# Experts 4 to 7 of a routed feed-forward layer computed on their kept tokens alone

### Which function is being tuned?

```python
x = x + attention0(layernorm(x), ctx)          # x: (16, 128, 128), 2048 tokens of 128
x = x + moe(layernorm(x), Wr, W1, W2)
x = x + attention1(layernorm(x), ctx)          # keys and values from ctx only
x = x + ffn(layernorm(x))

def moe(x, Wr, W1, W2):                        # 8 experts, hidden width 512, top 2
    probs = softmax(x @ Wr)
    topk_probs, topk_experts = top_k(probs, 2)
    cap = 640                                  # ceil(2048 * 2 * 1.25 / 8)
    for e in range(8):
        g_masked = where(token chose e, its gate, -inf)
        vals, idx = top_k(g_masked, cap)       # at most 640 tokens are kept
        g = where(isfinite(vals), vals, 0)
        y = y.at[idx].add(g[:, None] * (relu(x[idx] @ W1[e]) @ W2[e]))
```

### Which lines change?

Experts 0 to 3 still run on all tokens, experts 4 to 7 on 640 slots each. The rank of every kept token within its expert is turned into a row number of a table `xe` in HBM; a choice that belongs to experts 0 to 3, or wasn't kept, gets a number that is out of bounds for the store. 32 indirect DMAs of GpSimd (16 tiles, two choices) store the normalised tokens to these rows. Each of the experts 4 to 7 loads its 640 rows, transposes them, splits them into high and low parts (ScalarE, VectorE), and works in parts of 384 and 256 slots. Its outputs go to a second table `ye`. When all are stored, 32 indirect DMAs gather two rows for every token, and VectorE adds them to `x_all`, scaled. Groups 0 and 1 are gathered and added ahead of attention 1, groups 2 and 3 within it. In experts 2 and 3 VectorE does the scaled add alone, in place of GpSimd's add. The table `xe` is cleared during attention 0, and the normalised tokens are kept in a tile of their own that shares its memory with the mask.

The diff, cut to its core:

```diff
+            def store_rows(s):
+                sp.wait_ge(y_used[s % 2], 2 * TG + s // 2 + 1)
+                g = s % 2
+                sp.dma_start(rows(ye, s // 2, g), ytmp[g][:, 0:PARTS[g].stop - PARTS[g].start, :]).then_inc(y_stored[g], 16)
...
+            load_rows(0)
+            sp.wait_ge(m_down[1], 8)
+            load_expert(5, 1)
+            load_rows(1)
+            for j in range(SPARSE):
+                store_rows(2 * j)
+                if j < 2:
+                    sp.wait_ge(m_down[1], 2 * TG + j + 1)
+                    load_expert(6 + j, j)
+                    load_rows(j + 2)
+                store_rows(2 * j + 1)
...
+            def gather(tg):
+                for b in range(TT * tg, TT * tg + TT):
+                    for n in range(2):
+                        nc.gpsimd.indirect_dma_start(out=y_early[n][:, b, :], out_offset=None, in_=ye,
+                                                     in_offset=bass.IndirectOffsetOnAxis(ap=index[:, n, b:b + 1], axis=0),
+                                                     bounds_check=ROWS, oob_is_err=False).then_inc(gathered[tg], 16)
...
+            pool.wait_ge(cleared, 16 * (SPARSE + 1))
+            pool.wait_ge(slot_ready, 1)
+            for b in range(B):
+                for n in range(2):
+                    nc.gpsimd.indirect_dma_start(out=xe, out_offset=bass.IndirectOffsetOnAxis(ap=index[:, n, b:b + 1], axis=0),
+                                                 in_=tokens[:, b, :], in_offset=None, bounds_check=ROWS - 1, oob_is_err=False).then_inc(scattered, 16)
...
+            for n in range(TG):
+                for part in range(2):
+                    normalised_values(n, part)
+
             for p in range(2):
...
+                pool.wait_ge(y_stored[p], 16 * SPARSE)
+            gather(0)
+            gather(1)
+            queries(1, 0)
+            gather(2)
             attention(1)
...
+            relu(1, 0)
+            relu(1, 1)
+            slots()
+            add_early(0)
+            add_early(1)
+            add_gated(0)
+            for s in range(2, 2 * TG):
+                relu(1, s)
+                if s == TG + 2:
+                    low_weights(4)
+                add_gated(s - 1)
+            add_gated(2 * TG - 1)
+            low_weights(5)
+            rest_of_rows(0)
...
+            combined(0)
             group_rstd(0)
...
+            low_queries(1, 0)
+            combined(1)
             group_rstd(1)
...
+            def up_rows(s):
...
+                for k in range(KT):
+                    pe.wait_ge(m_relu[k], DENSE + s)
+                    high, low = (a[p][:, k * P:(k + 1) * P] for a in (w1h, w1l))
+                    T.matmul(bank[4 + k][:, 0:w], high, high_rows(j, g), start=True, stop=False)
+                    T.matmul(bank[4 + k][:, 0:w], high, low_rows(j, g), start=False, stop=False)
+                    T.matmul(bank[4 + k][:, 0:w], low, high_rows(j, g), start=False, stop=True).then_inc(m_up[k], 1)
...
+            turn_rows(0)
+            up_rows(0)
+            for s in range(2 * SPARSE):
+                if s % 2 == 0 and s // 2 + 1 < SPARSE:
+                    turn_rows(s // 2 + 1)
+                if s + 1 < 2 * SPARSE:
+                    up_rows(s + 1)
+                down_rows(s)
             turn_queries(1, 0)
```

More of the change, by code:

```diff
@@ L39, with build @@
 DIGITS = 15
-def build(nc, t, kx, qx, out):
+SPARSE = 4
+ROWS = SPARSE * CAP
+CW = CAP // P
+def build(nc, t, kx, qx, xe, ye, out):
     with ExitStack() as ctx:
@@ L129, in build @@
         gateT = pT[:, 1, 0, :]
+        slotT = pT[:, 1, 1, :]
+        slot = sb("slot", [P, B, SPARSE])
+        index = sb("index", [P, 2, B], I32)
+        share = sb("share", [P, 2, B])
         cmpT = [pT[:, 2, n, :] for n in range(3)]
@@ L170, in build @@
         cap_in, cap_turned = sem("cap_in"), sem("cap_turned")
[L171 to L174, removed]
+        cap_cmp, cap_cnt, cap_thr = (sem(f"cap_{n}") for n in ("cmp", "cnt", "thr"))
+        slot_ready, scattered, cleared = (sem(n) for n in ("slot_ready", "scattered", "cleared"))
+        rows_in = [sem(f"rows_in{p}") for p in range(2)]
+        rows_turned, rows_high, rows_low, zeroed, c_stat = (sem(n) for n in ("rows_turned", "rows_high", "rows_low", "zeroed", "c_stat"))
+        y_stored = [sem(f"y_stored{p}") for p in range(2)]
+        gathered = [sem(f"gathered{n}") for n in range(TG)]
+        kept_in, kept_turned = sem("kept_in"), sem("kept_turned")
+        x_split = sem("x_split")
         w_round, w_split = ([sem(f"w_{n}{p}") for p in range(2)] for n in ("round", "split"))
@@ L328, in attention @@
                         late_loads()
+                    if l == 0 and i == 4:
+                        sp.wait_ge(zeroed, 1)
+                        zeros = hid[0][:, :, :].rearrange("p k t -> p (k t)")
+                        for j in range(SPARSE):
+                            sp.dma_start(rows(xe, j).rearrange("p c d -> p (c d)"), zeros[:, 0:CW * D]).then_inc(cleared, 16)
+                        sp.dma_start(ye[ROWS:ROWS + P, :], zeros[:, 0:D]).then_inc(cleared, 16)
                     if l == 0 and i in (3, 5):
@@ L336, in _, with load_rows @@
             attention(0)
[L337 to L340, removed]
+            def load_rows(j):
+                if j == 0:
+                    sp.wait_ge(scattered, 16 * 2 * B)
+                    sp.wait_ge(x_split, TG)
+                elif j > 1:
+                    sp.wait_ge(rows_turned, j - 1)
+                sp.dma_start(loaded(j), rows(xe, j).rearrange("p c d -> p (c d)")).then_inc(rows_in[j % 2], 16)
+            def store_rows(s):
+                sp.wait_ge(y_used[s % 2], 2 * TG + s // 2 + 1)
+                g = s % 2
+                sp.dma_start(rows(ye, s // 2, g), ytmp[g][:, 0:PARTS[g].stop - PARTS[g].start, :]).then_inc(y_stored[g], 16)
+            for e in range(2, 5):
+                sp.wait_ge(m_down[1], 2 * e - 2)
+                load_expert(e, e % 2)
+            load_rows(0)
+            sp.wait_ge(m_down[1], 8)
+            load_expert(5, 1)
+            load_rows(1)
+            for j in range(SPARSE):
+                store_rows(2 * j)
[4 more added lines that the diff above has]
+                store_rows(2 * j + 1)
             attention(1)
@@ L492, in attention @@
                     values(i + 2)
+                    if l == 0 and i == 2:
+                        pool.wait_ge(k_stored[0], 96)
+                        nc.gpsimd.memset(hid[0][:, :, :].rearrange("p k t -> p (k t)")[:, 0:CW * D], 0.0).then_inc(zeroed, 1)
                     if i in (1, 5):
@@ L536, in _ @@
             split_expert(1, 0)
-            for p in range(2):
[L539 to L573, removed]
@@ L746, in relu, with round_weights @@
                     nc.scalar.activation(hid[s % 2][:, k, :], bank[4 + k][:, :], ACT.Relu).then_inc(m_relu[k], 1)
[L748 to L752, removed]
+            def round_weights(e, ups):
+                act.wait_ge(ld_e[e % 2], 32 * (e // 2) + 32)
+                act.wait_ge(m_up[KT - 1], ups)
+                nc.scalar.copy(w1h[e % 2][:, :], w1b[e % 2][:, :]).then_inc(w_round[e % 2], 1)
@@ new lines, in round_rows, with keep_rows @@
+            def round_rows(j):
+                act.wait_ge(rows_turned, j + 1)
+                act.wait_ge(m_up[KT - 1], (DENSE - 2, DENSE, DENSE + 2, DENSE + 4)[j])
+                for g in range(2):
+                    nc.scalar.copy(high_rows(j, g), bank[2 + g][:, 0:columns(g).stop - columns(g).start]).then_inc(rows_high, 1)
+            def keep_rows(s):
+                g = s % 2
+                act.wait_ge(m_down[g], 2 * TG + s // 2 + 1)
+                if s > 1:
+                    act.wait_ge(y_stored[g], 16 * (s // 2))
+                n = PARTS[g].stop - PARTS[g].start
+                nc.scalar.copy(ytmp[g][:, 0:n, :], bank[g][:, 0:n * D].rearrange("p (c d) -> p c d", c=n)).then_inc(y_used[g], 1)
@@ new lines, in _ @@
+            for s in range(2 * TG):
+                relu(1, s)
+                if s == TG + 1:
+                    round_weights(4, DENSE - TG)
+            round_weights(5, DENSE)
+            round_rows(0)
+            for s in range(2 * SPARSE):
+                j, g = s // 2, s % 2
+                act.wait_ge(m_down[g], 2 * TG + j)
+                for k in range(2):
+                    act.wait_ge(m_up[k], DENSE + s + 1)
+                    w = columns(g).stop - columns(g).start
+                    nc.scalar.activation(hid[g][:, k, 0:w], bank[4 + k][:, 0:w], ACT.Relu).then_inc(m_relu[k], 1)
+                if s in (3, 5):
+                    round_weights(5 + s // 2, DENSE + s - 1)
+                if g == 0 and j + 1 < SPARSE:
+                    round_rows(j + 1)
+                if s:
+                    keep_rows(s - 1)
@@ L852, in _ @@
                 V.memset(desc[:, e:e + 1], float(E - e))
+            for e in range(SPARSE):
+                V.memset(offset[:, e:e + 1], float(e * CAP))
```

(129 more changed lines are left out.)

146 lines of the change are left out of this document (82 added, 64 removed).

### What did one profiled run look like?

One profiled execution on the slowest core, in us unless ns is written; L12 is line 12 of the kernel. 1 busy time (PEld: TensorE's weight loads), 2 busy tenths in 40 slices (PEclk: granted clock), 3 DMA queues, 4 the chain that ended last, 5 costly groups with the idle time before them and its releaser, 6 DMA issues.

```text
span 526.4 us, 10257 instructions
## 1 busy us (share of the span) xinstructions
PE 456.9 (87%) x3829; PEld 352.5 (67%) x3829; DVE 278.0 (53%) x804; ACT 190.6 (36%) x380; POOL 190.6 (36%) x323
## 2 busy tenths in 40 slices
PE   1577989899989999799999999999469788887897
PEld 0343656566658988699999999998436555554476
DVE  3616657666624667733333333336765777864471
ACT  1334443545454444211111111113033546655632
POOL 8913113126323501092241133674801142525220
PEclk9879999999989999999999999999755999988899
DMA  8573877341000010101010103000414344300002
GB/s 252 136 243 83 212 245 187 92 89 29 17 2 1 1 41 1 41 2 33 8 42 0 40 0 82 1 1 1 120 61 90 92 101 112 82 15 2 0 21 61
DMA packets 37293, 34.70 MB, mean 66 GB/s; under 512 B 18176, under 2 KB 29056, under 8 KB 37248
## 3 DMA queue, kind: packets, MB, share of 16 engines
q1 hardware_dynamic: 35136, 33.05, 23.6%
q10 hardware_dynamic: 2112, 1.05, 0.7%
HBM read 20.85 MB, written 13.24 MB: 65 GB/s over the span
## 4 chain that ended last, share of the span: by engine, by line
PE 70%; DVE 13%; issue 6%; ACT 6%; POOL 2%; DMA 2%; SPq 0%; DVEq 0%; ACTq 0%; POOLq 0%
PE bank L1386 21%; PE bank L1284 8%; PE bank L1235 6%; PE bank L1380 5%; PE bank L1382 5%; PE bank L1381 5%; ACT pT L666 5%; PE bank L1253 4%; PE bank L1259 3%; PE bank L1234 3%; DVE negmax L911 2%; DMA ctxT<-in_ctxT 2%; PE bank L1266 2%; PE bank L1504 2%; PE bank L1311 2%
## 5 line engine op out<-in xcount | busy, mean ns | idle before, releaser
L1386 PEld LDWEIGHTS bank<-w2b,hid 128*128 128x128 f32 x1024 | 119.9, 192 | 2.6 <-issue 0.5
L1386 PE MATMUL bank<-w2b,hid 128*128 128x128 f32 x1024 | 121.5, 276 | 0.0
L911 DVE TENSOR_REDUCE negmax<-bank 128x4 fp32r<-128x480 f32 x128 | 83.6, 657 | 60.9 <-PE bank L1235 60.2
L666 ACT ACTIVATE pT<-bank 120x512 f32<-120x512 f32 x128 | 67.0, 598 | 23.4 <-PE bank L1259 14.5
L1235 PE MATMUL bank<-kd,qs 128*128 128x480 f32 x128 | 69.3, 545 | 6.0 <-DVE negmax L911 3.6
L746 ACT ACTIVATE hid<-bank 128x512 f32<-128x512 f32 x48 | 28.6, 598 | 112.9 <-PE bank L1382 111.2
L1284 PE MATMUL bank<-pT,vb 120*18 120x128 f32 x1024 | 44.6, 296 | 17.0 <-ACT pT L666 16.8
L564 POOL TENSOR_TENSOR x_all<-x_all,ytmp 128x512 f32<-128x512 f32 x24 | 30.9, 1289 | 73.4 <-DVE ytmp L1067 67.5
L1380 PE MATMUL bank<-xh,w1h 128*128 128x512 f32 x128 | 54.6, 426 | 1.5 <-DVE hid L1061 1.5
L1067 DVE TENSOR_TENSOR ytmp<-bank,gate 128x512 f32<-128x512 f32 x24 | 16.6, 692 | 64.9 <-PE bank L1386 64.9
L1382 PE MATMUL bank<-xh,w1l 128*128 128x512 f32 x128 | 50.8, 397 | 0.0
(11 more groups left out here) (196 smaller groups left out, 690.9 us busy)
## 6 DMA issues: line engine op xcount, KB each, us to landing
qs<-qx SPq DMA_DIRECT2D x32, 192.0 KB
kd<-kx SPq DMA_DIRECT2D x128, 45.0 KB
qx<-qh SPq DMA_DIRECT2D x16, 256.0 KB, 3.0
kx<-hid SPq DMA_DIRECT2D x3, 720.0 KB, 6.7
qx<-ql SPq DMA_DIRECT2D x8, 256.0 KB, 3.8
w1b<-in_w SPq DMA_DIRECT2D x8, 256.0 KB, 2.7
w2b<-in_w SPq DMA_DIRECT2D x8, 256.0 KB, 3.6
kx<-yo_all SPq DMA_DIRECT2D x2, 960.0 KB, 8.5
```

The costliest lines, as they stand in the source:

```text
L666: nc.scalar.activation(pT[0:S2, j, :, :], ST[j][0:S2, :].rearrange("k (g q) -> k g q", g=G), ACT.Exp, scale=SCALE).then_inc(a["probs"], 1)
L911: V.tensor_reduce(negmax[:, g, :, MAXROW], SQ[(5 * b + g) % 2][:, 0:J * S2].rearrange("p (j k) -> p j k", j=J), X, ALU.max, negate=True).t ...
L1386: last = T.matmul(bank[s % 2][:, b * D:(b + 1) * D], hid[s % 2][:, k, b * P:(b + 1) * P], w2b[s // TG][:, k, :], start=(k == 0), stop=(k = ...
```

### How long did it take before?

| | |
|---|---|
| median of three runs | 526.33 us (524.88 to 537.63) |
| profiled execution, its own time | 528.08 us |
| span of the profiled execution | 526.4 us |
| mean granted TensorE clock | 0.944 |
| TensorE matmul busy (PE) | 456.9 us, 87% |
| TensorE weight load busy (PEld) | 352.5 us, 67% |
| VectorE busy (DVE) | 278.0 us, 53% |
| ScalarE busy (ACT) | 190.6 us, 36% |
| GpSimd busy (POOL) | 190.6 us, 36% |
| chain that ended last | PE 70%, DVE 13%, issue 6%, ACT 6%, POOL 2%, DMA 2% |

### Faster or slower?

The kernel now needs 2.4% more time.

The changed kernel took 538.54 us (median of three runs, 537.84 to 546.86) against 526.33 us. The ratio is 1.024, with a 95% interval of 1.017 to 1.031; measured a second time it was 1.016 (1.005 to 1.027). The change makes the kernel 1.6 to 2.4% slower. The forecast was 512 us. In ratios, executions with disturbed clocks are left out.

The account below looks back on a forecast made before the run. The prediction took TensorE alone to bound experts 4 to 7. From 526 us it took 58 off, then added 8 for VectorE work and first rows, 31 for the passage and 5 for attention 1: 512 us, range 495 to 532.

Parts of the forecast that it names:

- the size of the gain: Experts 4 to 7: 101.3 us of TensorE work becomes about 43 us with transposes and waits, removing 58 us.
- The matmuls of experts 4 to 7 bound the kernel there: Experts 4 to 7: TensorE alone bounds them at full clock; the matmuls fall from 101.3 to 31.7 us on 640 slots.
- Slot numbers, early adds and the first rows: Around the experts: VectorE's slot numbers and early adds expose some 5 us ahead of a ReLU; first rows cost 3 us.
- the 32 indirect stores hide beside experts 2 and 3: Experts 2 and 3: the 32 stores should pass beside them, in about 45 us.
- The passage becomes serial: Last matmul to attention 1: copy, store, gathers, landing and queries run serially, 43 us, 31 us more than before.
- The price of an indirect gather: Passage to attention 1: assumed 1.2 us each on GpSimd, so 16 gathers take 19 us.
- Adds, gathers and clock in attention 1: Attention 1: adds, statistics and gathers inside it, and a lower clock after the idle passage, cost about 5 us.
- The strongest way to the other side: GpSimd takes 2 us per indirect DMA: gathers add 13 us, stores outlast experts 2 and 3 by about 15; 540 us.

### Why was the prediction wrong?

The forecast was 512 us, 14 us faster, within 495 to 532; measured was 538.54 us, 12 us slower.

**The step that failed** is the size of the gain: experts 4 to 7 were to take 43 us in place of 101.3 us and took 54.6 us in place of 102.9 us, so 48.3 us went instead of 58. Two smaller terms failed with it: 5 us were put down for attention 1 and what follows, which cost 11.3 us, and nothing for attention 0, where 4.9 us came on top.

**The main cause of the measured outcome.** The experts became 45 us shorter, and 34 us of that were lost at once between the last expert and attention 1, as every token now needs the outputs of all experts from HBM before its queries can start. From the last W2 matmul to the first maxima of attention 1 the kernel before took 11.7 us and the changed one 45.8 us. When the adds and gathers of the first two token groups were left out, so that their queries could be prepared beside the experts again, this passage took 19.6 us and the kernel fell to 0.964 of the time before, 27 to 31 us under the change. The rest of the gain, and 9 us more, went in attention 1 (+11.3 us), in attention 0 (+4.9 us) and in experts 0 to 3 (+4.7 us).

Point by point:

- *The matmuls of experts 4 to 7 bound the kernel there, and on 640 slots 58 us go.* That they bound it was right. The size was 10 us too large: with the wait for the first rows counted apart, as in the forecast, the four experts took 54.6 us where 43 us were forecast (and 102.9 us before, not 101.3 us), so 48.3 us went. The forecast had 36 us of work for TensorE (matmuls and transposes) and 7 us of waits. In the trace TensorE waited for 12.1 us and was busy for 42.5 us. Two things were missing. The allowance was for short ReLU and copy steps and not for a load: the rows of experts 6 and 7 were requested after a wait for the end of experts 4 and 5, and TensorE stood 4.8 and 4.7 us for them. And there was no term for the clock: it fell to 0.50 behind such waits, and its mean over the phase was 0.81, where it had been 1.00 before. With these two loads issued early and nothing else changed, the phase took 44.4 us, with TensorE busy for 38.1 us at a mean clock of 0.88.
- *Slot numbers, early adds and the first rows cost 8 us, and the 32 indirect stores hide beside experts 2 and 3.* Right in size: experts 0 to 3 became 4.7 us longer and the first rows came 2.8 us late. The stores took 1.28 us each, and GpSimd had issued the last at 277.1 us, ahead of the last dense matmul at 279.4 us. But the first rows could be requested only when the last store had landed, at 279.03 us, so of the stores 2.8 us did not hide.
- *The passage becomes serial and costs 31 us more.* That it becomes serial was right, and the size is near, 34.1 us, with some luck. The price of an indirect gather was assumed at 1.2 us, with no row behind it, and was 1.30 us. The forecast put 16 gathers and 2 us of landing ahead of the queries' rows, and nothing for adds and statistics. In the trace the first rows waited for 8 gathers (10.2 us), their landing (3.1 us), and 6.4 us of adds and statistics; by chance this is only 1.0 us less than GpSimd needed to its 16th gather. The forecast also ended the new passage at the first scores and the old one at the first maxima, which came 3.5 us behind the scores (384.43 - 380.88). From the normalised rows to the first maxima it is 22.2 us before and 22.1 us after, and with that in place of 18.6 us the forecast passage would have been 46 us, where 45.8 us were measured. With plain loads in place of the gathers the passage was still 31.6 us. So 14 us of the 34 hang on the indirect form, and 20 us on the dependence itself: store, landing, adds and statistics stand one behind the other before the queries can start.
- *Adds, gathers and clock in attention 1 cost 5 us.* The step was mis-sized: 11.3 us. With the 16 late adds left out, the stretch to the end fell by 10.0 us, where the adds are 4.6 us. The granted clock over this stretch was 0.88 in the kernel before, 0.81 and 0.77 in two traces of the changed kernel, and 0.85 without the late adds. So these adds cost about twice their own time; how they bring the clock down is not shown, as the low stretches stood at other places in the two traces.
- *Nothing was put down for attention 0.* This was missed. The first expert matmul came 4.9 us later. The kernel clears its table with DMAs ahead of the queries' transfer in the same queue, and TensorE waited for 2.95 us up to 96.7 us (2.4 us in a second trace), a wait that the kernel before does not have. No run left the clears out, so this cause is argued. Part of the 4.9 us is chance: in the second trace of the changed kernel it was 2.0 us, and in the trace of the kernel without the first groups' gathers the same mark stands at 155.88 us, as before.
- *The strongest way to the other side, an indirect DMA at 2 us, gives 540 us.* The time came out so, but by luck, not in this way: the price was 1.30 us, and the stores held the experts up for 2.8 us, not 15 (64 us of stores in 45 us would by the forecast's own numbers have left 19).

Added up: 9.7 us of gain that did not come, 3.1 us in the passage, 6.3 us in attention 1 and 4.9 us in attention 0, less 0.5 us for experts 0 to 3 and the first rows, are the 23.5 us between the forecast difference of -14 us and the span's +9.5 us. No single step failed by its sign; a margin of 14 us was too small for four terms that all erred to the same side. The largest of the four is the gain of the experts.

### What carries over to other kernels?

When dense work is replaced by work on chosen rows, count what the dense form gave for free: each token group was complete early, and the next stage started beside the last expert. Ask at which moment the first input of the next stage is ready, not when the last matmul ends. Here the experts became 45 us shorter, and 34 us of that came back in this one passage. In a queue that also waits for weights, issue loads in the order in which their conditions are met: with two loads of rows moved ahead of such a wait and nothing left out, the changed kernel went from 1.6 to 2.4% slower than the kernel before to 1.4% faster (ratio 0.986, 0.979 to 0.993). And when short waits come into a stretch that ran without a gap, price the clock too, not only the waits.

### What did the runs show of the hardware that was not expected?

An indirect DMA of 128 rows of 512 bytes held GpSimd for 0.97 us as a store and 1.00 us as a gather, 1.28 and 1.30 us from one to the next, steady but for the first few stores. These took longer (1.24, 2.57 and once 1.53 us), as VectorE was at work on the early adds; that this was the cause was not tested.

Transfers that nothing needed before the experts stood ahead of others that were needed at once. SyncE's queue of the changed kernel in attention 0 (the clears of `xe` and `ye`, then queries), and TensorE's wait:

```profile
84.06 0.95 SPq L366 DMA_DIRECT2D xe<-hid  x1
85.06 0.84 SPq L367 DMA_DIRECT2D ye<-hid  x1
...
86.00 1.99 SPq L334 DMA_DIRECT2D qs<-qx  x4
...
96.70 0.56 PE L1400 MATMUL bank<-mb_all,identb 128*128 128x480 bf16 x1 [2.95 <-issue]
```

The chain that ended last goes through these queries for 6.75 us, and in the kernel before it runs through TensorE here. That the clears are the cause was not tested by a run without them. In the 5 us from 95 us on, which hold the end of this wait, the granted clock was 0.67; in the kernel before it was 1.00 there.
